# Output projection with rows added in SBUF behind the PSUM copy, and a down stage with its stored rows read in two steps

**Trace summary.** The page is one execution under the profiler, slowest core; times in us unless marked ns, Lnnn a source line. Parts: engine busy times, 40 slices in busy tenths (PEclk is TensorE's granted clock), DMA queues, the critical chain, the costliest instruction groups (busy, mean ns, idle before and its releaser), DMA issues.

```text
span 2306.9 us, 36536 instructions; the slowest of 8 cores (2285.7 to 2306.9 us)
## 1 busy us (share of the span) xinstructions
PE 2166.6 (94%) x10904; PEld 1080.5 (47%) x10904; DVE 1720.4 (75%) x2013; ACT 1005.6 (44%) x1618; POOL 743.0 (32%) x516
## 2 busy tenths in 40 slices
PE   6899999999999999667999999999999969999996
PEld 4555564646556463222444444444444424444442
DVE  6667778696968767412999888899898955667567
ACT  5556666566666667111443443434434331033003
POOL 4543534435343300000554454454544520000000
PEclk9999999999999999888999999999999989999998
DMA  9843342515243155354222222233333275778885
GB/s 285 246 116 97 106 127 62 147 53 160 72 133 104 49 160 115 110 150 123 92 92 88 92 77 92 92 94 119 107 115 115 92 234 191 231 232 199 245 230 174
DMA packets 146158, 312.40 MB, mean 135 GB/s; under 512 B 31408, under 2 KB 39728, under 8 KB 135216
## 3 DMA queue, kind: packets, MB, share of 16 engines
q1 hardware_dynamic: 127536, 276.50, 39.5%
q10 hardware_dynamic: 18432, 33.56, 5.7%
HBM read 265.44 MB, written 39.85 MB: 132 GB/s over the span
## 4 chain that ended last, share of the span: by engine, by line
PE 77%; DMA 10%; DVE 7%; issue 3%; SPq 1%; ACT 1%; ACTq 0%; POOL 0%; DVEq 0%; POOLq 0%
PE bank L907 33%; PE bank L937 14%; PE bank L764 10%; PE bank L759 9%; DMA xr<-xb 6%; PE bank L832 4%; PE bank L797 4%; DVE rb L1189 1%; DMA wf<-wip 1%; PE bank L843 1%; DMA raw<-dwp 1%; DMA xl<-accs 1%; DVE tsum L1169 1%; PE bank L718 1%; DVE q L1108 1%
## 5 line engine op out<-in xcount | busy, mean ns | idle before, releaser
L907 PE MATMUL bank<-bc,wc 128*128 128x512 bf16 x3584 | 778.5, 380 | 7.6 <-DVE xst L1220 7.6
L907 PEld LDWEIGHTS bank<-bc,wc 128*128 128x128 bf16 x3584 | 351.2, 98 | 434.9 <-issue 14.8
L1568 ACT ACTIVATE ebig<-bank,biasc 128x512 bf16<-128x512 f32 x512 | 348.5, 688 | 251.9 <-PE bank L797 244.9
L764 PE MATMUL bank<-xn,wbf 128*128 128x512 bf16 x1536 | 380.8, 381 | 3.6 <-POOL wbf L1807 2.2
L937 PE MATMUL bank<-wd,hd 128*128 128x512 bf16 x1280 | 299.0, 387 | 34.8 <-DVE hd L1305 26.8
L759 PE MATMUL bank<-wbf,xn 128*128 128x256 bf16 x2048 | 259.0, 273 | 0.6 <-ACT k L1555 0.6
L1807 POOL CAST wbf<-wf 128x512 bf16<-128x512 f32 x192 | 200.5, 1068 | 132.9 <-DMA wf<-wip 114.3
L764 PEld LDWEIGHTS bank<-xn,wbf 128*128 128x128 bf16 x1536 | 151.0, 98 | 189.1 <-issue 14.0
L759 PEld LDWEIGHTS bank<-wbf,xn 128*128 128x128 bf16 x2048 | 200.2, 98 | 64.7 <-issue 3.4
L937 PEld LDWEIGHTS bank<-wd,hd 128*128 128x128 bf16 x1280 | 125.1, 99 | 198.6 <-issue 59.1
L1661 ACT ACTIVATE sg<-sg,gsc_sb 128x512 f32<-128x512 f32 x128 | 92.4, 722 | 258.1 <-DVE sg L1281 158.4
(11 more groups left out here) (112 smaller groups left out, 2552.0 us busy)
## 6 DMA issues: line engine op xcount, KB each, us to landing
raw<-dwp SPq DMA_DIRECT2D x288, 256.0 KB, 4.2
wf<-wip SPq DMA_DIRECT2D x192, 256.0 KB, 3.8
wr<-gbp SPq DMA_DIRECT2D x32, 1024.0 KB, 4.9
wr<-ubp SPq DMA_DIRECT2D x32, 1024.0 KB, 5.6
xt<-xb SPq DMA_DIRECT2D x16, 1024.0 KB, 11.2
wf<-wop SPq DMA_DIRECT2D x64, 256.0 KB, 4.5
wobs<-wst SPq DMA_DIRECT2D x64, 128.0 KB, 3.3
wob<-wobs SPq DMA_DIRECT2D x4, 2048.0 KB, 10.0
```

The costliest lines, as they stand in the source:

```text
L764: m = e.matmul(self.pj[n % 2][:, :], self.wbf[0 if kind[0] == "Q" else 1][:, c * 256 + half:c * 256 + half + 128], self.xn2[t][:, c * 512: ...
L907: m = e.matmul(self.bank[n % 8][:, :], self.wc[j % 2][:, w * 1024 + c * 128:w * 1024 + (c + 1) * 128], self.bc[b][:, c, :], start=(c == 0) ...
L1568: e.activation(self.ebig[:, kb * 512:kb * 512 + 512], self.psc[n % 2][:, :], AF.Exp, bias=self.biasc[g % 2][:, hh:hh + 1], scale=SCALE).th ...
```

**Timings so far.**

| | before |
|---|---|
| time, median of 3 runs | 2313.09 us (2307.39 to 2320.47) |
| profiled execution: time, span of its slowest core | 2308.59 us, 2306.9 us |
| spans of the 8 cores | 2285.7 to 2306.9 us |
| TensorE (PE) busy | 2166.6 us, 94% of the span |
| VectorE (DVE) busy | 1720.4 us, 75% |
| ScalarE (ACT) busy | 1005.6 us, 44% |
| GpSimd (POOL) busy | 743.0 us, 32% |
| DMA | 312.40 MB, mean 135 GB/s |

**Reference program.**

```python
def layer(x):                                   # x: 4 x 2048 x 2048, float32
    xn = layernorm(x)
    # attention with its own norm, 16 heads, rotary on half of each head, and its own residual
    Xn = layernorm(xn) * ln_w + ln_b
    Q, K, V = split(Xn @ W_in); Q, K = rope(Q), rope(K)
    attn = softmax(Q @ K.T / sqrt(128)) @ V @ W_out + xn
    # feed-forward with int weights, (w - 128) * scale for each output row
    g, u = xn @ Wg.T, xn @ Wu.T                 # 2048 -> 8192
    ffn = (silu(g) * u) @ Wd.T                  # 8192 -> 2048
    return x + attn + ffn
```

**Modification.** In the output projection ScalarE copies a whole tile from PSUM into an SBUF slot `xst` (six in place of eight), with the bias `nmr`, and this frees the bank. VectorE adds `x * (1 + rstd)` to the slot with one operation, in an order (`ADDED`) that is three whole tiles behind the copy; the early tiles are added to from PSUM at once, and their rows come later. The ring of `xr` has five tiles in place of three, and ScalarE no longer scales them. In the down stage the stored rows of `h` are read without their columns 512 to 1023 first, one slice with each weight block from the 10th to the 23rd, and those columns behind them with the 24th to 37th. The adds behind the third group are spread over three steps, and the order and steps in which output tiles are finished change. Of the last eight output tiles, four still have their `accs` tile added ahead of the last product; the other four take in the product first and have `accs` (loaded into `late`) added by GpSimd.

The diff, without the semaphores' declarations and empty lines:

```diff
--- before.py
+++ after.py
@@ -72,6 +72,8 @@
     FILL[2 + _i * 61 // len(_ORDER)].append(_item)
 LATE = [8, 9, 10, 11, 0, 12, 1, 2, 13, 3, 4, 14, 5, 6, 15, 7] + list(range(16, 32))
+WHOLES = [_t for _t in LATE if _t >= 8]
+EARLY = [_t for _t in LATE if _t < 8]
 WHOLE = [sum(_t >= 8 for _t in LATE[:_i + 1]) for _i in range(32)]
 BEGUN = [_i + 1 - WHOLE[_i] for _i in range(32)]
@@ -141,15 +143,20 @@
     BY_ACT.append((BY_ACT[-1] if _i else 0) + any(len(_x[1]) == 1 for _x in _group))
 DONE = []
 DONE_STEP = []
 for _f in range(2):
     DONE += [(_t, 2 * _f + 1, 4 + _t) for _t in range(4)] + [(_t, 2 * _f, _t) for _t in range(4)]
-    for _t in range(4):
-        DONE += [(4 + _t, 2 * _f, 4 + _t), (4 + _t, 2 * _f + 1, 8 + _t)]
+    DONE += [(4 + _t, 2 * _f + _q, 4 + 4 * _q + _t) for _q in range(2) for _t in range(4)]
     DONE_STEP += [64 * _f + _k for _k in (36, 39, 42, 45)]
-    DONE_STEP += [64 + _k for _k in ((-12, -10, -8, -6, 4, 5, 6, 8, 9, 10, 12, 13) if _f == 0 else
-                                     (52, 53, 54, 55, 56, 57, 58, 59, 60, 61, 62, 63))]
+    DONE_STEP += ([54, 56, 58, 60, 67, 68, 70, 71, 73, 74, 76, 77] if _f == 0 else
+                  [118, 119, 120, 121, 122, 123, 124, 125] + [STEPS] * 4)
+ADDED = list(range(8))
+for _n in range(8):
+    ADDED += [8 + 2 * _n, 9 + 2 * _n, -1 - _n]
 class Program:
@@ -250,8 +257,8 @@
         wob_at = [145152, a + 49152, 87808, 145152]
         self.wob = [at(f"wob{i}", [128, 8192], BF16, o) for i, o in enumerate(wob_at)]
-        self.xr = [at(f"xr{i}", [128, 512], F32, o) for i, o in enumerate((112384, 114432, 227072))]
-        self.xst = [at(f"xst{i}", [128, 512], F32, (161536, 136960)[i // 4] + 2048 * (i % 4)) for i in range(8)]
+        self.xr = [at(f"xr{i}", [128, 512], F32, o) for i, o in enumerate((112384, 114432, 227072, 141056, 143104))]
+        self.xst = [at(f"xst{i}", [128, 512], F32, (161536, 136960)[i // 4] + 2048 * (i % 4)) for i in range(6)]
@@ -281,6 +288,8 @@
         self.xl = [at(f"xl{i}", [128, 512], F32, 110336 + 2048 * i) for i in range(3)]
         self.dsc = [at(f"dsc{i}", [128, 512], F32, o) for i, o in enumerate((227072, 159488))]
+        self.late = [at(f"late{i}", [128, 512], F32, o) for i, o in enumerate((93952, 104192, 157440, 108288))]
         self.tail = [at(f"tail{i}", [128, 512], F32, o) for i, o in enumerate((89856, 98048))]
         self.sums = [at(f"sums{i}", [128, 512], F32, 132864 + 2048 * i) for i in range(12)]
...
@@ -509,15 +519,15 @@
         for p in range(28, 30):
             e.wait_ge(self.s_hd[p % 2], 16 * 7)
         e.wait_ge(self.s_m, 7 * NJ)
-        for i in range(2):
-            self.load_h(e, i)
         e.wait_ge(self.s_h, 64)
-        for q in range(2):
-            self.load_ds(e, q)
         for n in range(8, len(RAW)):
-            if n < 14:
-                for i in (2 * (n - 7), 2 * (n - 7) + 1):
-                    self.load_h(e, i)
+            if 10 <= n < 24:
+                self.load_h(e, n - 10)
+            elif 24 <= n < 38:
+                self.load_hu(e, n - 24)
+            elif n < 40:
+                if n >= 38:
+                    self.load_ds(e, n - 38)
             if RAW[n] == (84, 0):
                 e.wait_ge(self.s_fn, 16)
@@ -611,7 +621,13 @@
             e.dma_start(out=self.d["hs"][p - 16, :, :], in_=self.hring[p % 2][:, :]).then_inc(self.s_hd[p % 2], 16)
     def load_h(self, e, i):
-        e.dma_start(out=self.hback[i][:, :], in_=self.d["hs"][i, :, :]).then_inc(self.s_hb[i // 2], 16)
+        for lo, hi in ((0, 512), (1024, 2048)):
+            e.dma_start(out=self.hback[i][:, lo:hi], in_=self.d["hs"][i, :, lo:hi]).then_inc(self.s_hb[i // 2], 16)
+    def load_hu(self, e, i):
+        e.dma_start(out=self.hback[i][:, 512:1024], in_=self.d["hs"][i, :, 512:1024]).then_inc(self.s_hu, 16)
     def load_ds(self, e, q):
         e.dma_start(out=self.dsc[q % 2][:, :], in_=self.d["dsp"][q, :, :]).then_inc(self.s_ds[q % 2], 16)
@@ -926,7 +942,7 @@
                 e.wait_ge(self.s_h, 64)
                 for q in range(7):
-                    e.wait_ge(self.s_hb[q], 32)
+                    e.wait_ge(self.s_hb[q], 64)
             for j, (first, _, rows) in enumerate(GROUPS[g]):
                 for t in range(4):
                     if k == 0:
@@ -1203,29 +1219,42 @@
         self.vmark(e.tensor_scalar(self.r1p[:, 0:NTO], self.rstd[:, 0:NTO], 1.0, None, ALU.add))
         e.tensor_mul(self.nmr[:, 0:NTO], self.ngm[:, 0:NTO], self.rstd[:, 0:NTO]).then_inc(self.s_r1p, 1)
         self.rows_of_products(e, 0, 2)
-        done = 2
+        done, m = 2, 0
+        e.wait_ge(self.s_r1p, 1)
         for i in range(32):
             k = LATE[i]
-            e.wait_ge(self.s_po, i + 1)
             if k < 8:
-                e.tensor_add(self.early[k][:, :], self.po[i % 4][:, :], self.early[k][:, :]).then_inc(self.s_poa, 1)
-                e.wait_ge(self.s_xn, i + 1)
-                e.wait_ge(self.s_poa, BEGUN[i])
-                e.tensor_add(self.early[k][:, :], self.early[k][:, :], self.xr[i % 3][:, :]).then_inc(self.s_pob, 1)
-            else:
-                n = WHOLE[i] - 1
-                if n >= 8:
-                    e.wait_ge(self.s_as[n % 8], 16 * (n // 8))
-                e.wait_ge(self.s_xn, i + 1)
-                e.tensor_add(self.xst[n % 8][:, :], self.po[i % 4][:, :], self.xr[i % 3][:, :]).then_inc(self.s_poe, 1)
+                e.wait_ge(self.s_po, i + 1)
+                e.scalar_tensor_tensor(out=self.early[k][:, :], in0=self.po[i % 4][:, :], scalar=self.nmr[:, k:k + 1],
+                                       in1=self.early[k][:, :], op0=ALU.add, op1=ALU.add).then_inc(self.s_poa, 1)
+            while WHOLE[i] >= 3 and m <= ADDED.index(WHOLE[i] - 3):
+                self.add_rows(e, m)
+                m += 1
             if k in (0, 2, 4):
                 self.rows_of_products(e, done, done + 1)
                 done += 1
             if i == 25:
+                e.wait_ge(self.s_po, 24)
                 self.prep_first(e, 0)
-            if i == 27:
+            if i == 28:
                 self.prep_second(e, 0)
+        for m in range(m, 32):
+            self.add_rows(e, m)
+    def add_rows(self, e, m):
+        n = ADDED[m]
+        tile = WHOLES[n] if n >= 0 else EARLY[-1 - n]
+        dst, t = self.xst[n % 6] if n >= 0 else self.early[tile], tile % NTO
+        e.wait_ge(self.s_xr[m % 5], 16 * (m // 5 + 1))
+        if n >= 0:
+            e.wait_ge(self.s_poe, n + 1)
+        else:
+            e.wait_ge(self.s_poa, -n)
+        e.scalar_tensor_tensor(out=dst[:, :], in0=self.xr[m % 5][:, :], scalar=self.r1p[:, t:t + 1], in1=dst[:, :],
+                               op0=ALU.mult, op1=ALU.add).then_inc(self.s_xa, 1)
     def rows_of_products(self, e, lo, hi):
@@ -1295,10 +1324,12 @@
                 m = e.tensor_tensor(self.wd[i % 3][j][:, :], one[:, :], two[:, :], ALU.subtract)
         if i // 16 % 4 < 3:
             m.then_inc(self.s_wd, 1)
+        if i == 25:
+            e.wait_ge(self.s_hu, 16 * 14)
         if i < 16 and k == 8:
             e.wait_ge(self.s_h, 64)
         if i < 16 and k > 8:
-            e.wait_ge(self.s_hb[k - 9], 32)
+            e.wait_ge(self.s_hb[k - 9], 64)
         for j, (_, _, rows) in enumerate(group):
             if len(rows) == 3:
                 one, two, op = rows
@@ -1312,16 +1343,16 @@
             if border:
                 self.add_first(e, i // 16 - 1)
             self.weights_vector(e, i)
-            if border:
-                self.add_rest(e, i // 16 - 1)
+            if i % 64 in (50, 51, 52):
+                self.add_rest(e, i // 64, i % 64 - 50)
             while n < 32 and DONE_STEP[n] == i:
                 if n < 24:
                     self.finish_vector(e, n)
                 else:
                     self.before_vector(e, n)
                 n += 1
-        for n in range(24, 32):
-            self.last_vector(e, n)
+        for t in range(4):
+            self.last_vector(e, t)
     def adds(self, e, dst, one, two, op=ALU.add):
         e.tensor_tensor(dst[:, :], one[:, :], two[:, :], op).then_inc(self.s_ed, 1)
@@ -1359,21 +1390,22 @@
                 e.wait_ge(self.s_ed, 32 * f + 18 + 2 * t)
                 self.adds(e, at[8 + t], at[8 + t], b[4 + t])
-    def add_rest(self, e, n):
-        f, g = n // 4, n % 4
-        at, b, base = self.sums, self.bank, self.products(n)
-        if g == 2:
+    def add_rest(self, e, f, part):
+        at, b, base = self.sums, self.bank, self.products(4 * f + 2)
+        if part == 0:
             for t in range(4):
                 e.wait_ge(self.s_ed, 32 * f + t + 1)
                 e.wait_ge(self.s_ea, 12 * f + 9 + t)
                 self.adds(e, at[t], at[t], at[4 + t])
-            for t in range(4):
-                e.wait_ge(self.s_pg, base + 4 + t + 1)
-                e.wait_ge(self.s_ed, 32 * f + 13 + t)
-                self.adds(e, at[t], at[t], b[t])
-                e.wait_ge(self.s_ed, 32 * f + 9 + t)
```

(138 more changed lines are left out.)

**After the run.** Run time went down by 3.7%.

| | before | after |
|---|---|---|
| profiled execution: time | 2308.59 us | 2218.55 us |
| span of its slowest core | 2306.9 us | 2217.0 us |
| time, beside each other on the chip | median 2313.03 us | 2218.26, 2218.55 and 2243.77 us |
| TensorE busy, share of the span | 2166.6 us, 94% | 2139.2 us, 96% |
| granted clock, mean over the span, by core | 0.978 to 0.983 | 0.992 to 0.997 |

The ratio of the times is 0.9626, with a 95% interval from 0.954 to 0.9711.

The account below looks back on a forecast made before the run. TensorE was taken to bound most of the kernel, but to wait for others in the two stretches changed. Gains of 25 + 14 + 5 = 44 us gave 2313 - 44 = 2269 us, range 2246 to 2293.

Parts of the forecast that it names:

- the output projection: Output projection: TensorE waits 33.0 us for PSUM banks held by nearly serial row loads; 25 us of it counted as gained.
- the opening of the down stage: Down stage opening: stored rows sent ahead of weights leave TensorE idle; most of 18.4 us should go, 14 us counted.
- adds and finish: Down stage: spread adds and fewer late finishing operations act on 5.55 us idle and a like middle gap; 5 us.
- the tail: Kernel's tail: still sixteen VectorE operations and now a GpSimd add; nothing gained.
- The way to no gain that was named: Projection: loads and stores land in 12.5 us, tiles go at about 4.7 us, down stage stays DMA-bound; about 2306 us.

**Why the forecast had the right cause and half the gain.**

The forecast was a gain of 44 us, to 2269 us (2246 to 2293): 25 in the output projection, 14 at the opening of the down stage, 5 from its adds and finish, nothing in the tail. The stages gave 64.7 us up to the down stage, 25.7 in it and 0.4 behind it, and the time, 2218.26 to 2243.77 us, lies below the range.

**The main cause.** The output projection was paced by its row loads, one behind the other, and the change lets up to five be in flight. Before, 32 loads filled 150 us, ScalarE waited 142.4 us for them, and the stage took 153 us. ScalarE scaled tile i + 2 before it stored tile i and issued load i + 3 (two tiles ahead, not one, as the forecast had it), so one load was in flight. With five row tiles and up to three loads in flight, and nothing else changed but two slots of `xst` fewer, the projection and gate stages fell from 937.0 to 879.7 us; with the whole new projection, to 872. So 57 of 65 us come with the loads in flight alone, and the copy out of PSUM adds some 7 us behind them. The two overlap: with the copy but one load at a time the two stages took 907 us, 30 less than before, while the loads' issues took 119 us in place of 150; they were still bound by loads. In that kernel ScalarE's copies had to wait for loads as well, so what the copy alone can give is not shown.

**The step that failed: the projection was put at 25 us and gave 64.7.** The forecast took TensorE's waits between 980 and 1091 us, 33.0 us, as the most that could be gained, and three quarters of that. Three things were missing:

- The stage began at 922 us. Over its whole length the waits were 46.0 us, and 7.6 more in the first gate products.
- Where TensorE waited about half of the time its clock was lower: 0.76 from 940 to 1000 us and 0.57 in the first gate products, beside 0.93 between them, where it waited 16.2 of 75.3 us; after the change it was 0.95 and 1.00. The same 400 matmuls were busy for 103.9 us before and 88.5 after. These 15.4 us, some 9.5 of them by an estimate from the clock, stood in the profile as work, not as waiting. The forecast saw the clock and did not count it. The Trainium skill, "TensorE: Matmul & The Clock Gate", section "What's actually happening", says that the array's clock is gated by how busy it has lately been; the traces agree, above all the kernel with one load at a time, whose clock is 1.00 from 930 to 990 us, with 3.9 us of waits, and 0.85 and 0.75 from there, when the waits are longer.
- The waits did not have to be shared out with a remainder: after the change 2.1 us are left in the projection. Another 8.6 us come back at the gate, where VectorE's last row adds stand ahead of the next weights.

A better bound was at hand: the stage's length less its work at full clock. In the kernel before, 112 matmuls of the gate at full clock take 24.19 us, 0.216 each; 400 make 86.4 us, and 153.3 - 86.4 = 66.9 us could go on that core. The projection there became 61.7 us shorter.

**The opening of the down stage: put at 14 us, measured 12.5, in part by luck.** With the stored rows loaded as before, and all else new, the down stage took 418.5 us in place of 406.0. The reason given, large row loads ahead of the weights, held: three long waits of VectorE for weights, of up to 12.8 us, became ten of up to 4.7. But the forecast expected most of the 18.4 us of waits to go, and 11.0 us stayed. TensorE's idle time in the first 50 us fell from 19.7 to 10.8 us; the rest of the gain is a clock of 1.00 in place of 0.86, which the forecast had not counted.

**Adds and finish: put at 5 us, measured 9.2.** This is the step from 427.7 us, with the down stage of before behind the new projection, to 418.5. The forecast counted TensorE's idle time at the end, 5.55 us, and a like gap at the middle; a third one, 4.9 us from 2086 to 2145 us, where VectorE waited for tiles of `accs` and for weights, was left out. On core 7 TensorE's waits behind the opening fell from 12.4 to 6.9 us by this step, and VectorE's waits for tiles of `accs` from 5.3 to 0.8 us. Which of the spread adds and the new order of the finish gave more was not tried apart.

**The tail: put at nothing, measured 0.4 us.** From the last matmul to the end it is 13.8 us before and 13.4 after; the four adds on GpSimd, beside sixteen VectorE operations as before, did not lengthen it.

**The way to no gain that was named.** Loads and stores closer together were to land as late as in the down opening, in 12.5 us, and a tile to go every (12.5 + 1.5) / 3 = 4.7 us, hardly faster than before. They did slow down: row loads landed in a median 9.1 us in place of 4.6. By the same formula that is 3.5 us a tile, about the time of its 16 matmuls (3.46 us at 0.216). DMA was 98% busy at the end of the stage, and 2.1 us of waits were left in the projection, so the danger was real, and just not reached there. The Trainium skill, "DMA: Bandwidth & Descriptors", section "Issuing engines are not separate DMA queues", says that transfers of all issuing engines share the same 16 DMA engines; the longer landing beside that share agrees with it.

**What to carry to other kernels.**

When a stage waits for something in small pieces, bound the gain by the stage's whole length less its work at full clock, not by the sum of its waits: part of the work in between can be slowed too and is booked as busy. It is a bound and not a forecast: of 66.9 us in the projection 61.7 came, but in the down stage only 25.5 of 47.0 (434.1 us on the same core, less 1,792 matmuls at 0.216). Look at how many loads of a ring are really in flight: a ring of three had one, since the engine that issues the next load stood waiting for the last, and a ring of five in the same loop had up to three. Deepening that ring alone gave nine tenths of what the larger rewrite of the projection gave.

**What was not expected of the hardware.**

Loads of 256 KB one at a time landed in a median 3.8 us in one kernel and 4.6 us in another with the same loads; what else was on the queues differed, and the runs do not separate the reasons. With up to five in flight they took 9.1 us each, and the stage still moved 188 GB/s in place of 126.
